# A gated cross-attention layer: the first tokens of the feed-forward kept on chip, its weights taken later, and four key tiles in the first projection chunk

**Trace summary.** The page is one execution under the profiler, slowest core; times in us unless marked ns, Lnnn a source line. Parts: engine busy times, 40 slices in busy tenths (PEclk is TensorE's granted clock), DMA queues, the critical chain, the costliest instruction groups (busy, mean ns, idle before and its releaser), DMA issues.

```text
span 1871.2 us, 26565 instructions
## 1 busy us (share of the span) xinstructions
PE 1844.3 (99%) x9290; PEld 1231.8 (66%) x9290; DVE 1474.2 (79%) x2529; ACT 1071.8 (57%) x1895; POOL 1088.3 (58%) x415
## 2 busy tenths in 40 slices
PE   8999999999999999999999999999999999999998
PEld 6888886555555555555555545777888888888886
DVE  6456667888888888888888888787797887888987
ACT  4223224666666666666666775666565655655655
POOL 1000004889998999889998898673343333333333
PEclk9999999999999999999999999999999999999999
DMA  7658547643224554352234223992011010210110
GB/s 275 232 217 235 225 150 182 139 85 80 65 64 95 114 114 114 85 113 64 63 63 91 103 86 114 331 326 85 23 45 63 28 45 23 68 45 23 46 46 24
DMA packets 120901, 205.31 MB, mean 110 GB/s; under 512 B 11255, under 2 KB 44023, under 8 KB 120183
## 3 DMA queue, kind: packets, MB, share of 16 engines
q1 hardware_dynamic: 120780, 203.82, 37.8%
HBM read 127.68 MB, written 80.74 MB: 111 GB/s over the span
## 4 chain that ended last, share of the span: by engine, by line
PE 91%; DVE 3%; DMA 2%; POOL 2%; issue 1%; SPq 1%; ACT 0%; DVEq 0%; POOLq 0%; ACTq 0%
PE att_sm L229 15%; PE att_st L914 13%; PE prj_pj L598 13%; PE att_o L928 12%; PE att_st L1814 10%; PE att_sm L1814 10%; PE att_den L948 4%; PE att_sm L1834 3%; PE att_o L1834 3%; PE att_st L1834 3%; PE att_den L1834 3%; DMA mrg_xt<-in_x 1%; POOL mrg_rstd L1367 1%; PE prj_tp L612 1%; PE att_sm L1503 1%
## 5 line engine op out<-in xcount | busy, mean ns | idle before, releaser
L236 DVE TENSOR_REDUCE att_mx<-att_sm 128x1 f32<-128x512 f32 x1024 | 626.5, 682 | 142.4 <-PE att_sm L229 142.4
L838 ACT ACTIVATE att_probs<-att_st 128x512 f32<-128x512 f32 x1024 | 522.0, 604 | 256.9 <-PE att_st L914 253.6
L802 POOL TENSOR_TENSOR att_psum<-att_probs 128x2048 f32<-128x2048 f32 x95 | 435.4, 4583 | 112.7 <-ACT att_probs L838 112.7
L1661 POOL TENSOR_TENSOR ffn_a<-ffn_a,ffn_v 128x512 f32<-128x512 f32 x128 | 219.1, 1712 | 370.9 <-DVE ffn_v L1674 370.9
L229 PE MATMUL att_sm<-att_ks,att_qs 96*128 96x512 f32 x1024 | 430.6, 422 | 1.1 <-DVE att_mx L236 1.0
L914 PE MATMUL att_st<-att_qs,att_ks 98*128 98x512 f32 x1024 | 390.3, 403 | 2.3 <-ACT att_probs L838 1.8
L229 PEld LDWEIGHTS att_sm<-att_ks,att_qs 96*128 96x128 f32 x1024 | 192.5, 188 | 183.4 <-issue 88.0
L798 POOL TENSOR_TENSOR att_psum<-att_psum,att_probs 128x2048 f32<-128x2048 f32 x64 | 294.3, 4599 | 9.5 <-POOL att_psum L798 0.5
L928 PE MATMUL att_o<-att_probs,att_vg 128*32 128x512 f32 x2048 | 245.7, 597 | 0.0
L914 PEld LDWEIGHTS att_st<-att_qs,att_ks 98*128 98x128 f32 x1024 | 190.7, 189 | 73.4 <-ACT att_probs L838 32.0
L1610 ACT ACTIVATE ffn_g<-ffn_v,mrg_lower_bias 128x512 f32<-128x512 f32 x128 | 92.8, 725 | 226.1 <-DVE ffn_v L1674 223.1
(11 more groups left out here) (164 smaller groups left out, 3035.5 us busy)
## 6 DMA issues: line engine op xcount, KB each, us to landing
att_qs<-q_hi SPq DMA_DIRECT2D x64, 256.0 KB, 10.0
att_ks<-k_hi SPq DMA_DIRECT2D x32, 512.0 KB, 10.5
prj_xt<-in_x SPq DMA_DIRECT2D x8, 1024.0 KB, 11.6
k_hi<-prj_kh SPq DMA_DIRECT2D x8, 1024.0 KB, 5.0
k_lo<-prj_kl SPq DMA_DIRECT2D x8, 1024.0 KB, 7.6
v<-prj_vt SPq DMA_DIRECT2D x8, 1024.0 KB, 4.4
att_qs<-q_lo SPq DMA_DIRECT2D x32, 256.0 KB, 8.6
att_ks<-k_lo SPq DMA_DIRECT2D x16, 512.0 KB, 14.6
```

Of the source, the lines that this page charges most:

```text
L236: nc.vector.tensor_reduce(self.mx2[h % 2][:, i // SB, i % SB:i % SB + 1], self.sm_ps[i % RING][:], AX_X, ALU.max).then_inc(self.sm_read, 1)
L802: nc.gpsimd.tensor_tensor(total[:], probs[:, e % PS], probs[:, e % PS + 1], ALU.add).then_inc(sum_done, 1)
L838: nc.scalar.activation(probs[:, s % PS, j], st_ps[(GH * s + j) % SCORES % RING][:], ACT.Exp, scale=SCALE).then_inc(exp_done, 1)
L1661: nc.gpsimd.tensor_tensor(a[:, b], a[:, b], v[:, b], ALU.subtract).then_inc(f_done, 1)
```

**Timings so far.**

| | before |
|---|---|
| time, median of 3 | 1877.63 us (1873.62 to 1882.34) |
| the profiled execution: its own time, its span | 1873.08 us, 1871.2 us |
| TensorE busy | 1844.3 us, 99% |
| VectorE busy | 1474.2 us, 79% |
| ScalarE busy | 1071.8 us, 57% |
| GpSimd busy | 1088.3 us, 58% |
| chain that ended last | PE 91%, DVE 3%, DMA 2%, POOL 2% |
| DMA | 205.31 MB, mean 110 GB/s |

**Reference program.**

```python
def proj(x, w, b):
    return (x @ w.T + b).reshape(B, -1, 16, 32).transpose(0, 2, 1, 3)
qh, kh, vh = proj(layernorm(x), w_q, b_q), proj(ctx, w_k, b_k), proj(ctx, w_v, b_v)
attn = softmax(einsum('bhsd,bhtd->bhst', qh, kh) / sqrt(32))
o = einsum('bhst,bhtd->bhsd', attn, vh).transpose(0, 2, 1, 3).reshape(B, S, 512)
x = x + tanh(g_xattn[0]) * (o @ w_o.T + b_o)
h = fix8(pwlin_gelu(fix8(layernorm(x) @ w1 + b1)))      # fix8: rounded to multiples of 1/256
x = x + tanh(g_ffn[0]) * fix8(h @ w2 + b2)
```

**Patch.** In the first projection chunk the key bias has a semaphore of its own and is loaded ahead of x; the gates come last. Six banks serve that chunk (the three of the projection and three of the attention's). Each slice of weights and context feeds all four key tiles. VectorE's order in this chunk is new, and the last value tile is made in two parts around two groups of transposes.

In the merge the first two chunks' turned tokens are written to a buffer that stays on chip, where the feed-forward's first split reads them: their store and the later read are gone. Share m of the second weight is loaded at step m, and split at step m + 2; the last step splits three. Four shares may be under way.

```diff
-FIRST_VALUES = (("V", 0), ("V", 1), ("T", 0), ("T", 1), ("V", 2), ("T", 2), ("T", 3), ("V", 3))
+FIRST_HALF = (("V", 0), ("V", 1), ("V", 2), ("T", 0), ("T", 1), ("A", 3), ("T", 2), ("T", 3), ("B", 3))
...
+        def bank(c, n):
+
+            if isinstance(c, int) and c == 0:
+                return (pj + lead.sm_ps)[n % (BANKS + RING)]
+            return pj[n % BANKS]
...
             sp.dma_start(w_raw[2], weights(wvT)).then_inc(w_in[2], DMA)
+            sp.dma_start(bqk[:, 1], bk).then_inc(bk_in, DMA)
             sp.dma_start(xt[:, 0], x_v[0]).then_inc(x_in[0], DMA)
+            sp.dma_start(w_raw[0], weights(wqT)).then_inc(w_in[0], DMA)
+            sp.dma_start(bv_all[:], bv.partition_broadcast(P)).then_inc(b_in, DMA)
             sp.dma_start(bqk[:, 0], bq).then_inc(b_in, DMA)
-            sp.dma_start(bqk[:, 1], bk).then_inc(b_in, DMA)
-            sp.dma_start(bv_all[:], bv.partition_broadcast(P)).then_inc(b_in, DMA)
-            sp.dma_start(lead.gates[:, 0:1], g_x.partition_broadcast(P)).then_inc(b_in, DMA)
-            sp.dma_start(lead.gates[:, 1:2], g_f.partition_broadcast(P)).then_inc(b_in, DMA)
-            sp.dma_start(w_raw[0], weights(wqT)).then_inc(w_in[0], DMA)
             load(1, 1)
+            sp.dma_start(lead.gates[:, 0:1], g_x.partition_broadcast(P)).then_inc(gates_in, DMA)
+            sp.dma_start(lead.gates[:, 1:2], g_f.partition_broadcast(P)).then_inc(gates_in, DMA)
...
             w_high(2)
-            act.wait_ge(b_in, 5 * DMA)
             chunk(0, 0, True, first=True)
...
             def first_half():
-                for n in range(2):
-                    low(0, n, n, kl[:, n], kh[:, n], bqk[:, 1, n:n + 1])
+                key = lambda n: low(0, n, n, kl[:, n], kh[:, n], bqk[:, 1, n:n + 1])
+                dve.wait_ge(bk_in, DMA)
+                key(0)
                 moments(0, 0)
-                for n in range(2, KD):
-                    low(0, n, n, kl[:, n], kh[:, n], bqk[:, 1, n:n + 1])
+                key(1)
                 normalise(0, 0)
-                w_low(2, 0)
...
+                key(2)
+                w_low(2, 0, (0, 1))
+                x_low(0, 0)
+                x_low(0, 1)
+                w_low(2, 0, (2, 3))
+                x_low(0, 2)
+                x_low(0, 3)
+                key(3)
+                dve.wait_ge(b_in, 2 * DMA)
+                dve.wait_ge(v_stored, DMA)
+                for t in range(TT):
+                    add_bv(0, t)
...
                 for k in range(KD):
                     pe.wait_ge(w_lo_done, k + 1)
                     pe.wait_ge(c_lo_done, k + 1)
-                    for mt in range(2):
+                    for mt in range(KD):
                         cols = slice(mt * P, (mt + 1) * P)
...
+                        part(mt, split3(w_hi[:, 1, k, cols], w_lo[:, 1, k, cols], c_hi[:, k], c_lo[:, k]),
+                             k == 0, k == KD - 1)
...
-        sp.wait_ge(lead.pv_done, BSTEPS * BATCH + PS)
-        for n in range(2):
-            self.load_share(sp, n)
...
     def load_share(self, sp, n):
-        sp.dma_start(self.share(self.w2_raw, n), self.w2_v[KD + n // KD, n % KD]).then_inc(self.share_in[n % 2], DMA)
+        if n >= 4:
+            sp.wait_ge(self.share_hi, n - 3)
+        sp.dma_start(self.share(self.w2_raw, n), self.w2_v[KD + n // KD, n % KD]).then_inc(self.share_in[n % 4], DMA)
+
+    def shares(self, n):
+
+        return range(max(0, n - 2), min(n - 1, self.NCH) if n < self.NCH - 1 else self.NCH if n == self.NCH - 1 else 0)
...
     def first_high(self, act, k):
-        act.wait_ge(self.x_in, DMA)
-        self.nc.scalar.activation(self.x_hi[0][:, k], words(self.x_lo[0][:, k]), ACT.Copy).then_inc(self.x_hi_done, 1)
+        act.wait_ge(self.mg.xT_done, self.mg.KEPT * self.mg.TB)
+        self.nc.scalar.activation(self.x_hi[0][:, k], self.x_raw[:, k], ACT.Copy).then_inc(self.x_hi_done, 1)
...
-            if n >= 1:
+            if n - 1 >= mg.KEPT:
                 store_xT(n - 1)
-            if n + 2 < NCH:
-                sp.wait_ge(mg.share_hi, n + 1)
-                if n + 2 == NCH // 2:
+            for m in mg.shares(n + 2):
+                if m == NCH // 2:
                     sp.wait_ge(mg.norm_w_done, 1)
-                mg.load_share(sp, n + 2)
-            if n == mg.FFN_AT:
-                fd.load_first(sp)
+                mg.load_share(sp, m)
...
-            pool.wait_ge(mg.share_hi, n + 1)
-            nc.gpsimd.tensor_tensor(mg.share(mg.w2_lo, n), mg.share(mg.w2_raw, n), words(mg.share(mg.w2_hi, n)),
-                                    ALU.subtract).then_inc(mg.share_lo, 1)
+            for m in mg.shares(n):
+                pool.wait_ge(mg.share_hi, m + 1)
+                nc.gpsimd.tensor_tensor(mg.share(mg.w2_lo, m), mg.share(mg.w2_raw, m), words(mg.share(mg.w2_hi, m)),
+                                        ALU.subtract).then_inc(mg.share_lo, 1)
...
-            if n + 1 < NCH:
-                share_high(n + 1)
+            for m in mg.shares(n + 1):
+                share_high(m)
```

More of the change, by code:

```diff
@@ L316, in project_pass @@
         c0_in = [m.sem(f"c0_in{k}") for k in range(KD)]
+        bk_in = m.sem("bk_in")
         b_in = m.sem("b_in")
+        gates_in = m.sem("gates_in")
         x_in = [m.sem(f"x_in{i}") for i in range(2)]
@@ L448, in high @@
                 act.wait_ge(pj_done, TILES * c + n + 1)
-                nc.scalar.activation(dst, pj[n % BANKS][:], ACT.Identity, bias=bias).then_inc(hi_done, 1)
+                nc.scalar.activation(dst, bank(c, n)[:], ACT.Identity, bias=bias).then_inc(hi_done, 1)
             def chunk(i, par, more, first=False):
@@ L453, in chunk @@
                 act.wait_ge(k_stored, 2 * DMA * c + 2 * DMA)
+                if first:
+                    act.wait_ge(bk_in, DMA)
                 for n in range(KD):
@@ L463, in chunk @@
                 act.wait_ge(q_stored, 2 * DMA * c + 2 * DMA)
+                if first:
+                    act.wait_ge(b_in, 2 * DMA)
                 for n in range(KD):
@@ L473, in _ @@
             w_high(2)
-            act.wait_ge(b_in, 5 * DMA)
             chunk(0, 0, True, first=True)
             chunk(0, 1, True)
+            act.wait_ge(gates_in, 2 * DMA)
             nc.scalar.activation(lead.gates[:], lead.gates[:], ACT.Tanh).then_inc(lead.gate_done, 1)
@@ L524, in low @@
                 dve.wait_ge(hi_done, 8 * c + nth + 1)
-                nc.vector.scalar_tensor_tensor(out=dst, in0=pj[n % BANKS][:], scalar=bias, in1=hi.bitcast(F32),
+                nc.vector.scalar_tensor_tensor(out=dst, in0=bank(c, n)[:], scalar=bias, in1=hi.bitcast(F32),
                                                op0=ALU.add, op1=ALU.subtract).then_inc(pj_free, 1)
@@ L536, in add_bv @@
                 dve.wait_ge(pj_done, TILES * c + 4 + t + 1)
-                nc.vector.tensor_tensor(vt[:, t], pj[(4 + t) % BANKS][:], bv_all[:], ALU.add).then_inc(pj_free, 1)
+                nc.vector.tensor_tensor(vt[:, t], bank(c, 4 + t)[:], bv_all[:], ALU.add).then_inc(pj_free, 1)
             def first_half():
-                for n in range(2):
-                    low(0, n, n, kl[:, n], kh[:, n], bqk[:, 1, n:n + 1])
+                key = lambda n: low(0, n, n, kl[:, n], kh[:, n], bqk[:, 1, n:n + 1])
+                dve.wait_ge(bk_in, DMA)
+                key(0)
                 moments(0, 0)
-                for n in range(2, KD):
-                    low(0, n, n, kl[:, n], kh[:, n], bqk[:, 1, n:n + 1])
+                key(1)
                 normalise(0, 0)
-                w_low(2, 0)
[L548 to L554, removed]
+                key(2)
[10 more added lines that the diff above has]
+                    add_bv(0, t)
             def chunk(i, par, more, first=False):
@@ L581, in _ @@
             w_low(1, 2)
-            dve.wait_ge(b_in, 5 * DMA)
             chunk(0, 0, True, first=True)
@@ L597, in tile @@
                 for j, (lhsT, rhs) in enumerate(products):
-                    mm = nc.tensor.matmul(pj[n % BANKS][:], lhsT, rhs, start=(j == 0), stop=(j == len(products) - 1))
+                    mm = nc.tensor.matmul(bank(c, n)[:], lhsT, rhs, start=(j == 0), stop=(j == len(products) - 1))
                 mm.then_inc(pj_done, 1)
@@ L617, in keys, with value_products @@
                     feature_tile(c, mt, 1, mt, c_hi, c_lo)
+            def value_products(t):
+                rows = slice(t * P, (t + 1) * P)
+                return [pr for k in range(KD) for pr in
+                        split3(c_hi[:, k, rows], c_lo[:, k, rows], w_hi[:, 2, k], w_lo[:, 2, k])]
             def value_tile(c, t):
-                rows = slice(t * P, (t + 1) * P)
-                tile(c, 4 + t, [pr for k in range(KD) for pr in
-                                split3(c_hi[:, k, rows], c_lo[:, k, rows], w_hi[:, 2, k], w_lo[:, 2, k])])
+                tile(c, 4 + t, value_products(t))
             def queries(c):
@@ L630, in first_chunk, with part, freed @@
             def first_chunk():
```

(63 more changed lines are left out.)

**Forecast.** TensorE, busy for 99% of the span, was taken to bound the kernel, so only its holes at the two changed places could be recovered: 3.2 + 4.7 + 1.2 - 1.5 = 7.6 us off 1877.6, so 1870 us, range 1864 to 1877.

**After the run.** The kernel now needs 0.65% less time.

The changed kernel takes 1865.59 us (median of 6, 1862.74 to 1868.42), the kernel before 1877.66 us (median of 6): ratio 0.9935, 95% interval 0.9923 to 0.9948. That is 12.1 us, or 0.65%, faster. The profiled execution took 1862.80 us.

A forecast was written before the change was run, and what follows sets the result against it.

The forecast's parts named there:

- the likeliest case: Whole kernel: time within 0.5% of before, chance 0.61; faster by over 0.5% had 0.32, slower by over 0.5% had 0.07.
- the start: First projection chunk: six banks and four key tiles fed by each slice remove TensorE's waits of 0.46 and 2.71 us, 3.2 us off.
- the slower matmuls: Start of the kernel: matmuls 0.43 us apart until 11.3 us, claimed to stay, so no gain from them.
- The second wait: First chunk: TensorE's 2.71 us wait, placed before its third key tile, claimed to vanish.
- the last of five small loads: First chunk: ScalarE may not empty a key tile until it lands, claimed as the reason for TensorE's 2.71 us wait.
- The idle time of the merge: Merge, 1160 to 1265 us: TensorE idles 6.5 us; less traffic, later weight pieces and an earlier norm check recover some 4.7.
- The clock of the merge: Merge, after 1207.7 us: 24 matmuls at granted clock 0.67 cost about 2.5 us; by estimate half comes back.
- The late pieces' cost: Last merge step: two more weight pieces on ScalarE ahead of the feed-forward splits delay the next turned tokens by about 1.5 us.
- The way to a slower kernel: Merge: late pieces hold ScalarE and GpSimd 0.4 us in each of sixteen chunks, burst costs 5 us; near 1881 us.

**Why the prediction was right in direction and within its range, and which terms were mis-sized.**

The forecast was 1870 us, 7.6 us faster than 1877.6, with a range of 1864 to 1877; the kernel took 1865.59 us, 12.1 us faster, and the likeliest case was held to be a change of less than 0.5%, where it was 0.65%. The main cause is that TensorE's holes at two places, the first projection chunk and the merge, closed, and with them the stretches at a slow clock behind them: with the new first chunk alone the kernel was 0.42% faster than before, 7.9 us (5.4 to 10.1), with the new merge alone 0.34%, 6.4 us (3.8 to 9.2). Together that is 14.3 us, against 12.2 (9.8 to 14.5) for the whole change by its ratio: the parts add up within their intervals. Both parts were forecast too small: 3.2 us for the start and 4.7 + 1.2 - 1.5 = 4.4 us for the merge.

**The start, forecast at 3.2 us: the step that failed.** It summed two waits of one profiled execution, 0.46 and 2.71 us, and held that the slower matmuls stay. (The second wait is the one ahead of the fourth key tile, with all three banks full, and not of the third, as the prediction has it; the size is read rightly.) Against that execution 3.9 us were gained, some of it because the matmuls at half rate right at the start, whose number lies between six and twelve in the traces, were fewer. But the 2.71 us was a short instance. A second look at the same old code had 5.24 us there and nine half-rate matmuls behind it (granted clock 0.50), so that its second chunk began at 49.83 us and not 46.51; with the new start it began at 41.9 to 42.6 us in every trace. The profiled execution of before took 1873.08 us, 4.6 us under the median of its runs; a term read from it was likely to come out small.

**Why the wait is there.** The prediction named the last of five small loads, and in both traces of the old start it is what ended ScalarE's wait. But another wait ends close behind it. With the key bias given its own semaphore and loaded first, in the kernel before, the time fell by 0.19%, 3.6 us (1.5 to 5.4), against the start's 7.9 (5.4 to 10.1), and its trace still had a wait of 2.84 us at the same place. The bias had landed at 13.7 us and ScalarE was free at 15.66 us, but it began only at 17.62 us: by the order of the program it also waits for a semaphore that SyncE sets behind the issue of the next chunk's loads, and that issue took SyncE until 17.42 us. Three banks were full by 16.4 us and the first came free at 19.2 us. With six banks, and four key tiles fed by each slice, ScalarE's first key tile was full only at 17.3 us, when neither wait was left, and TensorE had no idle time in the rest of the chunk. The Trainium skill, "DMA: Bandwidth & Descriptors", section "Rules for kernel authors", advises to issue a load early and to wait on its semaphore late. For the bias the trace agrees: issued at 4.98 us, it was there 2 us before ScalarE could use it.

**The idle time of the merge, forecast at 4.7 of 6.5 us: a little too much.** It fell from 6.5 to 2.7 us in one pair of traces, 3.8 us; as 0.58 us of the 2.7 are new and belong to the late pieces below, 4.4 us of the old idle time went. The mechanism named, long x loads beside the stores and reads of the first tokens and a stand of SyncE at the check of the weight norms, shows in the traces. With the first 512 tokens stored and read back again, an x load of 8.07 us and an idle stretch of 1.87 us came back; with the weight pieces at their old places, a stand of SyncE of 5.2 us at the check of the norms and an idle stretch of 0.83 us ahead of the first transposes.

**The clock of the merge, forecast at half of 2.5 us: in the traces it all came back.** This is the term of the merge that was too small; TensorE's busy time fell by 3.2 us in all, and 0.7 of them are not traced to a cause. The projection behind the weight norms ran at a granted clock of 0.67 over 8.3 us before, and at 1.00 with the whole merge part, in all three of its traces (5.7 us of 24 matmuls instead of 8.2). TensorE had stood 1.88 us before the transposes and norms then, and 0.47 us in the first trace of the change. The idle length does not decide it alone: with the pieces early it stood 0.46 us at the same place and the clock fell, and with the merge part alone it stood 0.67 us and the clock stayed. The Trainium skill, "TensorE: Matmul & The Clock Gate", part 1 on the clock gate, section "What's actually happening", states that the array runs at half or at full rate only, and that the number of slow matmuls at a kernel's start differs from run to run. The traces agree: spacings of 0.43 and 0.23 us, and six to twelve slow ones at the start. Both traces of the whole change are of executions at its highest mean clock, 0.999, which five of twelve reached; that the clock held in the others is not shown.

**The late pieces' cost, forecast at 1.5 us: right in size, but only a part of it came where it was expected.** Three weight pieces in the last step delayed the transposes by 0.58 us, and the stretch behind the merge took 602.3 us instead of 601.3: 1.6 us. In the four traces without the late pieces that stretch was 601.3 us, in the four with them 602.2 to 602.3. So the merge's terms in this pair of traces are 4.4 + 3.2 - 1.6 = 6.0 us, against 4.4 forecast and 6.4 (3.8 to 9.2) measured with the new merge alone.

**The way to a slower kernel did not occur.** It had the late pieces hold ScalarE and GpSimd by 0.4 us in each of sixteen chunks. VectorE's normalisations in the middle of the merge came at 1210.24, 1217.01, 1223.73 and 1230.46 us: 6.7 us a step, as before.

**What stays open.** Each half of the merge part undone, with the rest of the change in place, made the merge 4.3 to 4.5 us longer in its one trace, but the ratios, 0.9931 (0.9915 to 0.9948) and 0.9932 (0.9913 to 0.9951), are those of the whole change (0.9935 and 0.9938), where 4.5 us would be 0.0024. By the medians either half alone seems to do as well as both, which the traces contradict. The traces were not of equal executions: mean granted clock 0.999 for the whole change, 0.998 and 0.997 for the two others. Five of twelve executions of the whole change reached 0.999 and took 1861.5 to 1863.2 us; none of the eight of the other two did, which chance alone would give about once in twenty (five high ones drawn from twenty, all among the twelve). At 0.997 and 0.998 the whole change took 1864.1 to 1866.3 us, the kernel with the tokens stored and read back 1866.3 to 1867.0, the one with the early pieces 1864.4 to 1867.6. The halves together may thus buy more executions at the highest clock, which more runs would have to show. What makes the clock fall in one execution and not in another was not tried.

Nor was a cheap rival for the start: three banks and two key tiles by slices as before, the bias apart, and SyncE's starting values set ahead of the loads. By estimate from the trace with the bias apart ScalarE would begin at 15.66 us instead of 17.62, and the wait of 2.84 us would shrink to 0.9. How much of the start's gain the banks and the four tiles are worth beyond that is not shown.

**What to carry to other kernels.**

A wait that hangs on a load's landing or on the clock varies from execution to execution: compare the profiled execution's time with the median before pricing a hole from it, and where it lies on the fast side, as here, the hole may be a short instance. When a stage waits for a late small load, look for the wait that ends next behind it on the same engine, also in the program where the profile names no releaser; moving the load alone uncovered a semaphore that was set late. More accumulators fed by each arriving slice let TensorE work past both. A hole in TensorE's row may cost twice, by its length and by the half-rate matmuls behind it.

**What the runs showed of the hardware that was not expected.**

The same wait of the same code was 2.71 us and 5.24 us in two executions. Behind 2.71 us of idle time matmuls ran 0.23 us apart; behind 2.84 and 5.24 us they ran 0.43 us apart for seven and nine matmuls, at a granted clock of 0.50, which is 1.2 GHz of 2.4. A load of 2 KB behind 3 MB on one queue took 8.7 us from issue to landing. Issuing a load of 1 MB kept SyncE 0.79 us at 5.74 us and 5.54 us at 11.88 us of the same trace, and what stood behind it in SyncE's program waited that long. Behind 64 matmuls of one column each the clock fell in five traces of kernels with all or half of the old merge, after idle stretches of 0.46 to 1.98 us, and in none of three with the new one.
